# Attention with a conditioning token on one NeuronCore: P written whole and permuted on reading, three score rounds evacuated by VectorE, the last pair's P turned by TensorE

## The chip, the cores and the metric

One NeuronCore of a Trainium2 chip runs the kernel. The metric is the device time of the whole program in microseconds, the median of several runs; a profiled execution of the same program gives the trace.

## What is computed

The reference has a batch of 128 sequences of 128 tokens with 512 features, 16 heads of 32, and one conditioning vector per sequence. In short:

```python
q, k_word, v_word = split(x @ c_attn_w + c_attn_b, 3)
k = concat([cond @ uk_w.T + uk_b, k_word])      # 129 keys
v = concat([cond @ uv_w.T + uv_b, v_word])
scores = q @ k.T / sqrt(32)
scores = where(kj <= qi + 1, scores, -10000.0) + concat([0, attention_mask])
x = x + (softmax(scores) @ v) @ c_proj_w + c_proj_b
w = weight * cond / sqrt(512)                   # per sequence, 512 x 512
w = w * rsqrt(sum(w * w) + 1e-8)
x = x + reshape(w @ reshape(x, (512, 128)))
```

All of it is in 32-bit floating point. The conditioning key is the first key in the reference; the kernel keeps it as the last column (`IMG`).

## The kernel before, in words

The 128 sequences are taken in 64 pairs (`Pair`), two sequences (`b` is 0 or 1) at a time. Each engine has its own program, a list of instructions written out by a `step(p, back, ahead)` per pair, and semaphores tie the engines together. The order within an engine is the order in which `step` writes it; nothing is scheduled by a tool. Step p works on the scores of pair p, on attention output, projection and modulation of pair p-1 (`back`), and on the K and Q projections of pair p+1 (`ahead`).

Most products are made of three matmuls: an operand is split into a high part (`_hi`, rounded to the matrix format) and the remainder (`_lo`), and `three_products` adds high by high, high by low and low by high. ScalarE makes the high part, VectorE the low part by subtraction.

TensorE's step: `scores_and_v` (L765) makes the scores in four rounds of two units. A unit is four heads of one sequence: 12 matmuls on 32-row tiles, four beside each other, into the four banks of the PSUM tensor `att`. After each round it issues six matmuls of V (L759). A round writes the same columns of `att` as the round before, so TensorE waits for `s_kept`, the evacuation of the round before. Then come half of `project_k`, `attend` (L795, which waits for `p_placed`), the other half, `project_out`, `project_q` and `modulated`.

ScalarE's step evacuates each round from `att` into the SBUF tensor `S`, with the scale (L466). GpSimd then puts -10000 on the non-causal entries by an affine select (L361). VectorE adds the attention mask and takes the row maximum of each head in one operation (`row_max`, L548), ScalarE makes the exponential with the row sum (`exps`, L409), VectorE inverts the sum (L559), GpSimd multiplies by it (`normalize`, L318). The result P must then be turned, keys onto partitions: VectorE transposes blocks of 32x32 from `S` into `pB` (`transpose_blocks`, L566), and DMAs through DRAM move the blocks to their place. SP issues them: `place_p` (L254) writes four strips of 32 partitions, each to a permuted place in `p_blocks`, and `take_p` (L262) reads all of it into `pT` in one DMA.

VectorE makes `xT_lo` of the next pair at the start of its step (L510); GpSimd ends its step with `add_bias` (L329), which adds the projection's bias to x. After the last step the last pair's P still takes the way through DRAM, and then `attend`, `project_out` and `modulated` follow for it.

## Time and profile before

| | |
|---|---|
| median of 3 runs | 2269.9 us (2268.71 to 2276.1) |
| profiled execution, its own time | 2270.28 us |
| span of the profiled execution | 2268.5 us |
| mean granted TensorE clock | 0.991 |
| TensorE, VectorE, ScalarE, GpSimd busy | 98%, 81%, 68%, 51% |
| chain that ended last | TensorE 90%, DMA 4%, GpSimd 2%, VectorE 2% |
| mean busy share of the DMA engines | 0.6 to 0.7 in most of the span |

Busy shares are averages over the whole span, so they tell which engine is never idle, not what a wait costs. A timeline has one line for each run of like instructions, with its start, the time from its first start to its last end, and in brackets the idle time before it with what ended it. Matmuls overlap: the distance of two starts is what one costs, not its duration.

### The profile page before, as it was taken

What the parts mean: (1) busy time and instruction counts of PE and PEld (TensorE: products, weight loads), DVE (VectorE), ACT (ScalarE), POOL (GpSimd) and SP (SyncE); (2) the same over time, 40 slices, a digit from 0 to 9 for tenths busy, and PEclk for the clock granted to TensorE, in tenths of its full rate; (3) what the DMA queues carried; (4) which work ended last, traced back from release to release, by engine and by line L of the source; (5) the groups of instructions that cost most, each with busy time, mean ns of one, the idle gap of its engine ahead of it and who ended that gap; (6) DMA issues with size and microseconds to landing.
All of it is one profiled execution on the core that took longest, in us unless ns stands there. A gap on an engine that the chain in (4) does not pass through costs nothing.

```text
span 2268.5 us, 60851 instructions
## 1 busy us (share of the span) xinstructions
PE 2228.2 (98%) x22632; PEld 1977.9 (87%) x22632; DVE 1841.6 (81%) x6542; ACT 1537.9 (68%) x5654; POOL 1162.8 (51%) x976
## 2 busy tenths in 40 slices
PE   8999999999999999999999999999999999999996
PEld 7798898888888888988988988988988888889885
DVE  6888888888788888888888888888888888888883
ACT  6677676676676676776776766766766766766762
POOL 3554554554554545545545545545545545555452
PEclk9999999999999999999999999999999999999997
DMA  6666666766667666667667667567667666666663
GB/s 225 191 175 178 204 173 187 205 175 191 192 181 198 188 180 203 180 183 206 178 181 208 173 182 208 169 191 200 181 191 198 180 194 189 181 201 185 181 194 93
DMA packets 166713, 423.92 MB, mean 187 GB/s; under 512 B 15760, under 2 KB 32144, under 8 KB 149648
## 3 DMA queue, kind: packets, MB, share of 16 engines
q1 hardware_dynamic: 166416, 420.03, 64.1%
q8 instruction: 178, 2.92, 0.5%
q14 instruction: 119, 0.97, 0.1%
HBM read 251.93 MB, written 168.03 MB: 185 GB/s over the span
## 4 chain that ended last, share of the span: by engine, by line
PE 90%; DMA 4%; POOL 2%; DVE 2%; issue 1%; SPq 0%; ACT 0%; POOLq 0%; DVEq 0%
PE B L759 16%; PE A L721 10%; PE B L721 10%; PE B L723 10%; PE B L722 10%; PE A L723 10%; PE A L722 10%; PE att L784 9%; PE att L795 5%; DMA pT<-p_blocks 2%; POOL S L318 2%; DMA p_blocks<-pB 1%; DVE pB L566 1%; POOL yx L307 1%; DVE S L548 1%
## 5 line engine op out<-in xcount | busy, mean ns | idle before, releaser
L318 POOL TENSOR_TENSOR S<-S,rz 128x512 f32<-128x512 f32 x512 | 554.8, 1108 | 531.4 <-DVE rz L559 531.4
L409 ACT ACTIVATE S<-S,nmax 128x129 f32<-128x129 f32 x2048 | 794.5, 405 | 0.1
L548 DVE CUSTOM_DVE_ANT_0 S<-S,maskb 128x129 f32<-128x129 f32 x2048 | 622.9, 370 | 70.8 <-POOL S L361 70.2
L466 ACT ACTIVATE S<-att 128x1032 f32<-128x1032 f32 x256 | 265.9, 1039 | 563.5 <-PE att L784 563.5
L361 POOL TENSOR_SCALAR_AFFINE_SELECT S<-S 128x1024 f32<-128x1024 f32 x256 | 291.7, 1140 | 490.9 <-ACT S L466 490.9
L409 ACT ACTIVATION_READ_ACCUMULATOR S<-S,nmax 128x1 f32 x2048 | 415.3, 203 | 0.0
L566 DVE STREAM_TRANSPOSE pB<-S 128x2048 f32<-128x2048 f32 x128 | 295.2, 2307 | 78.9 <-POOL S L318 78.9
L721 PE MATMUL A<-yx_hi,l_hi 128*128 128x256 f32 x1024 | 288.8, 282 | 8.7 <-DVE yx_lo L510 8.7
L721 PE MATMUL A<-xT_hi,w_hi 128*128 128x256 f32 x1024 | 293.7, 287 | 0.5 <-DVE w_lo L510 0.5
L722 PE MATMUL A<-yx_lo,l_hi 128*128 128x256 f32 x1024 | 287.4, 281 | 0.0
L723 PE MATMUL A<-yx_hi,l_lo 128*128 128x256 f32 x1024 | 287.3, 281 | 0.0
L721 PE MATMUL B<-xT_hi,w_hi 128*128 128x256 f32 x1024 | 286.8, 280 | 0.0
L723 PE MATMUL B<-xT_hi,w_lo 128*128 128x256 f32 x1024 | 286.0, 279 | 0.0
L722 PE MATMUL A<-xT_lo,w_hi 128*128 128x256 f32 x1024 | 285.9, 279 | 0.0
L723 PE MATMUL A<-xT_hi,w_lo 128*128 128x256 f32 x1024 | 285.9, 279 | 0.0
L722 PE MATMUL B<-xT_lo,w_hi 128*128 128x256 f32 x1024 | 285.8, 279 | 0.0
L759 PE MATMUL B<-w_hi,xT_hi 128*128 128x512 f32 x512 | 230.3, 450 | 0.0
L594 DVE SCALAR_TENSOR_TENSOR aT_lo<-att,vimgT,aT_hi 128x128 fp32r<-128x128 f32 x512 | 144.2, 345 | 102.8 <-ACT aT_hi L496 102.8
L721 PE MATMUL B<-wp_hi,aT_hi 128*128 128x512 f32 x512 | 203.9, 398 | 5.0 <-DVE aT_lo L594 5.0
L721 PEld LDWEIGHTS A<-xT_hi,w_hi 128*128 128x128 f32 x1024 | 192.1, 188 | 15.9 <-issue 12.3
L759 PE MATMUL B<-w_lo,xT_hi 128*128 128x512 f32 x512 | 203.6, 398 | 0.0
L723 PE MATMUL B<-wp_hi,aT_lo 128*128 128x512 f32 x512 | 203.4, 397 | 0.0
(82 smaller groups left out, 5400.4 us busy)
## 6 DMA issues: line engine op xcount, KB each, us to landing
p_blocks<-pB SPq DMA_DIRECT2D x512, 256.0 KB, 4.1
pT<-p_blocks SPq DMA_DIRECT2D x128, 1024.0 KB, 5.9
xT<-in_xt SPq DMA_DIRECT2D x64, 512.0 KB, 5.0
xin<-in_x SPq DMA_DIRECT2D x64, 512.0 KB, 5.5
vrow<-v_rows SPq DMA_DIRECT2D x64, 512.0 KB, 4.1
out<-xb SPq DMA_DIRECT2D x64, 512.0 KB, 8.5
maskb<-in_mask SPq DMA_DIRECT2D x64, 128.0 KB, 8.5
S<-in_wqkv SPq DMA_DIRECT2D x4, 512.0 KB, 7.9
```

What stands on the lines that cost most here:

```text
L318: nc.gpsimd.tensor_tensor(s, s, rz[:, b, heads].unsqueeze(2).to_broadcast([P, HC, P]), ALU.mult).then_inc(norm_done, 1)
L361: nc.gpsimd.affine_select(out=s, in_=s, compare_op=ALU.is_ge, fill=mask_out, base=0, pattern=[[0, 8], [-1, P]], channel_multiplier=1)\
L409: last = nc.scalar.activation(S[b][:, h, :], S[b][:, h, :], ACT.Exp, bias=nmax[:, b, h:h + 1], accum_out=zsum[:, b, h:h + 1])
L466: nc.scalar.activation(S[n // 2][:, heads, :].rearrange("p (c j) k -> p j c k", c=2), scores[:, :, :, 0:KEYS], ACT.Copy, scale=QSCALE).the ...
L548: last = nc.vector.tensor_tensor_reduce(out=S[b][:, h, :], in0=S[b][:, h, :], in1=maskb[:, p.slot, b, :], scale=1.0, scalar=LOWEST, op0=AL ...
L566: nc.vector.transpose(pB[b][:].rearrange("p j h q -> p h j q"), S[b][:, :, 0:P]).then_inc(blocks_done, 1)
L594: last = nc.vector.scalar_tensor_tensor(out=aT_lo[:, b, c, :], in0=att[:, b, P * c:P * c + P], scalar=vimgT[:, p.batch() + b, c:c + 1], in ...
L721: nc.tensor.matmul(out_ap, l_h, r_h, start=(i == 0), stop=False)
L722: nc.tensor.matmul(out_ap, l_h, r_l, start=False, stop=False)
L723: last = nc.tensor.matmul(out_ap, l_l, r_h, start=False, stop=(i == n - 1))
L759: last = nc.tensor.matmul(B[:, b, :], left, right, start=(n == m == 0), stop=(n == NC - 1 and m == 2))
L784: last = nc.tensor.matmul(att[:, j, to], q[rows, c, b, :], k[rows, c, b, :], start=(m == 0), stop=(m == 2))
```

## The change

P's way. `place_p` becomes one DMA: `pB` goes into `p_blocks` as it stands, 8 KB a partition. `take_p` becomes four DMAs, one for each group of 32 target partitions, and these do the permutation. The wait for `av_done`, which protects `pT`, moves from `place_p` to `take_p`.

Score rounds. There are three rounds of 3, 3 and 2 units, with eight V matmuls behind each. VectorE evacuates them (`keep_scores`), multiplying by a tile `causal_scale`, which holds the scale or zero; the second round needs two instructions, as its units lie in two sequences. ScalarE's evacuations and GpSimd's affine selects are gone. GpSimd adds a tile `causal_floor` (0 or -10000) to the mask of the next pair instead (`floor_mask`), and takes over `xT_lo`. The row maxima wait for `s_kept` and `floor_done`.

The last pair. It isn't transposed by VectorE and doesn't go through DRAM: TensorE transposes P by an identity (`turn_p`, four heads at a time into two banks in turn), VectorE and ScalarE copy it to `pT` (`keep_turned`). `modulated` of the pair before moves behind the last output projection; the last pair's goes to other banks, with its own split operands, and its output is stored in two halves.

Smaller moves in VectorE's step: the second half of `q_lo` comes ahead of the second transpose, and V of sequence 1 ahead of `aT_lo` of sequence 1.

```diff
-    pblocks = [nc.dram_tensor(f"p_blocks{b}", [HC, HD, HC, H * HD], F32, kind="Internal").ap() for b in range(2)]
+    pblocks = [nc.dram_tensor(f"p_blocks{b}", [P, HC, H * HD], F32, kind="Internal").ap() for b in range(2)]
+        ROUNDS = (range(0, 3), range(3, 6), range(6, 8))
 # SP, place_p
                 if p.k:
+                    sp.wait_ge(p_placed[b], p.count(64, 0))
+                sp.dma_start(pblocks[b], pB[b][:].rearrange("p j h q -> p j (h q)")).then_inc(p_sent[b], 16)
+            def take_p(p, b):
+                sp.wait_ge(p_sent[b], p.count(16, 16))
+                if p.k:
                     sp.wait_ge(av_done, p.at(-1).count(2, b + 1))
-                    sp.wait_ge(p_placed[b], p.count(16, 0))
-                for i in range(HC):
-                    sp.dma_start(pblocks[b][:, :, i, :].rearrange("j a f -> a j f"),
-                                 pB[b][HD * i:HD * i + HD].rearrange("p j h q -> p j (h q)")).then_inc(p_sent[b], 16)
-            def take_p(p, b):
-                sp.wait_ge(p_sent[b], p.count(64, 64))
                 if p.k == 0:
                     sp.wait_ge(unit_done, DN + 1)
-                sp.dma_start(pT[b][:].rearrange("p i h q -> p i (h q)"),
-                             pblocks[b].rearrange("j a i f -> (j a) i f")).then_inc(p_placed[b], 16)
+                for j in range(HC):
+                    sp.dma_start(pT[b][HD * j:HD * j + HD].rearrange("a i h q -> a i (h q)"),
+                                 pblocks[b][:, j, :].rearrange("(i a) f -> a i f", i=HC)).then_inc(p_placed[b], 16)
 # GpSimd
+            def floor_mask(p):
+                pool.wait_ge(mask_loaded[p.slot], p.dma())
+                rows = maskb[:, p.slot, :, 0:P]
+                nc.gpsimd.tensor_tensor(rows, rows, causal_floor[:].unsqueeze(1).to_broadcast([P, 2, P]),
+                                        ALU.add).then_inc(floor_done, 1)
+            def keep_xT_lo(p):
+                pool.wait_ge(xhi_done, p.count(1, 1))
+                nc.gpsimd.tensor_tensor(xT_lo[:, p.slot], xT[:], xT_hi[:, p.slot].bitcast(F32),
+                                        ALU.subtract).then_inc(xlo_done, 1)
             def step(p, back, ahead):
-                for b in range(2):
-                    for g in range(2):
-                        pool.wait_ge(s_kept, p.count(4, 2 * b + g + 1))
-                        s = S[b][:, 8 * g:8 * g + 8, 0:P]
-                        nc.gpsimd.affine_select(out=s, in_=s, compare_op=ALU.is_ge, fill=mask_out, base=0,
-                                                pattern=[[0, 8], [-1, P]], channel_multiplier=1)\
-                            .then_inc(sel_done, 1)
+                if ahead:
+                    keep_xT_lo(p.at(1))
...
+                if ahead:
+                    floor_mask(p.at(1))
                 add_bias(p)
 # ScalarE, step
-                for n in range(4):
-                    act.wait_ge(s_done, p.count(4, n + 1))
-                    if back and n % 2 == 0:
-                        act.wait_ge(blocks_done, p.at(-1).count(2, n // 2 + 1))
...
-                    nc.scalar.activation(S[n // 2][:, heads, :].rearrange("p (c j) k -> p j c k", c=2),
-                                         scores[:, :, :, 0:KEYS], ACT.Copy, scale=QSCALE).then_inc(s_kept, 1)
 # VectorE
+            def keep_scores(p, r):
+                units = ROUNDS[r]
+                dve.wait_ge(s_done, p.count(3, r + 1))
...
+                for b in range(2):
+                    kept = [n for n in units if n // NC == b]
+                    if not kept:
+                        continue
+                    first, at = kept[0] % NC, kept[0] - units[0]
+                    scores = att[:, :, KPAD * at:KPAD * (at + len(kept))].rearrange("p j (c k) -> p j c k", k=KPAD)
+                    heads = slice(HC * first, HC * (first + len(kept)))
+                    nc.vector.tensor_tensor(
+                        S[b][:, heads, :].rearrange("p (c j) k -> p j c k", j=HC), scores[:, :, :, 0:KEYS],
+                        causal_scale[:].unsqueeze(1).unsqueeze(1).to_broadcast([P, HC, len(kept), KEYS]),
+                        ALU.mult).then_inc(s_kept, len(kept))
             def step(p, back, ahead):
-                if ahead:
-                    keep_xT_lo(p.at(1))
-                row_max(p, 0, 0)
-                row_max(p, 0, 1)
-                row_max(p, 1, 0)
-                row_max(p, 1, 1)
+                keep_scores(p, 0)
+                row_max(p, 0, 0, 6)
+                keep_scores(p, 1)
+                row_max(p, 0, 6, H)
+                keep_scores(p, 2)
+                row_max(p, 1, 0, H)
+                if not ahead:
+                    return last_step(p)
 # TensorE, scores_and_v
-                for n in range(4):
-                    b = n // 2
-                    if n:
-                        pe.wait_ge(s_kept, p.count(4, n))
+                for r, units in enumerate(ROUNDS):
+                    if r:
+                        pe.wait_ge(s_kept, p.count(8, units[0]))
...
-                    for _ in range(6):
+                    for _ in range(8):
                         next(v_steps, None)
 # TensorE, after the last step
+            def turn_p(p, b):
+                for c in range(NC):
+                    pe.wait_ge(norm_done, p.count(8, NC * b + c + 1))
+                    if b and c == 2:
+                        pe.wait_ge(turned_act, 1)
+                    elif b or c >= 2:
+                        pe.wait_ge(turned_dve, NC + 1 if b and c == 3 else NC * b + c - 1)
+                    for j in range(HC):
+                        last = transpose(turned_bank(b, c)[:, P * j:P * j + P], S[b][:, HC * c + j, 0:P])
+                    last.then_inc(turned, 1)
             run_pairs(step)
+            pe.wait_ge(ident_ready, 2)
+            turn_p(LAST, 0)
             pe.wait_ge(alo_done, LAST.at(-1).count(2, 2))
-            for b in range(2):
-                attend(LAST, b)
-            pe.wait_ge(out_done, LAST.at(-1).count(2, 2))
+            attend(LAST, 0)
+            turn_p(LAST, 1)
+            attend(LAST, 1)
             pe.wait_ge(x1_done, LAST.at(-1).count(2, 2))
             for b in range(2):
                 project_out(LAST, b)
-            modulated(LAST, A)
+            modulated(LAST.at(-1), A)
+            modulated(LAST, late, y_hi, y_lo)
```

GpSimd's order in one step of the middle of the program, before (names of tiles stand as output<-inputs):

```order
L361 AFFINE_SELECT S<-S 128x8x128 x4
L318 TENSOR_TENSOR S<-S,rz 128x4x128 x4
L307 TENSOR_TENSOR yx<-xb,ysc 128x4x128
L318 TENSOR_TENSOR S<-S,rz 128x4x128
L307 TENSOR_TENSOR yx<-xb,ysc 128x4x128
L318 TENSOR_TENSOR S<-S,rz 128x4x128 x3
L329 TENSOR_TENSOR xb<-xin,pbias 128x1024
```

The same step with the change:

```order
L354 TENSOR_TENSOR xT_lo<-xT,xT_hi 128x1024
L363 TENSOR_TENSOR S<-S,rz 128x4x128 x4
L347 TENSOR_TENSOR yx<-xb,ysc 128x4x128
L363 TENSOR_TENSOR S<-S,rz 128x4x128
L347 TENSOR_TENSOR yx<-xb,ysc 128x4x128
L363 TENSOR_TENSOR S<-S,rz 128x4x128 x3
L341 TENSOR_TENSOR maskb<-maskb,causal_floor 128x2x128
L374 TENSOR_TENSOR xb<-xin,pbias 128x1024
```

Four affine selects, one behind each round, are gone; one subtraction stands ahead of the first normalisation and one addition ahead of the bias.

VectorE's order at the end of the last step with the change, from the second maximum of the last pair to the end (`aT_lo` of the pair before first, then of the last pair; `k_lo` takes the last pair's `yx_lo`):

```order
L586 TENSOR_TENSOR v<-B,vrow 128x512
L621 RECIPROCAL rz<-zsum 128x16
L661 SCALAR_TENSOR_TENSOR aT_lo<-att,vimgT,aT_hi 128x128 x4
L635 TENSOR_TENSOR xb<-B,xb 128x512 x2
L644 COPY pT<-att 128x4x128 x2
L621 RECIPROCAL rz<-zsum 128x16
L644 COPY pT<-att 128x4x128 x3
L661 SCALAR_TENSOR_TENSOR aT_lo<-att,vimgT,aT_hi 128x128 x4
L644 COPY pT<-att 128x4x128
L559 TENSOR_TENSOR yx_lo<-yx,yx_hi 128x4x128 x2
```

No block transpose stands there any more; six copies of turned P have taken the place of two.

## Rows read from the trace of the kernel before

**Rows 1.** The page: busy us of each engine, share of the span, instructions.
```profile
PE 2228.2 (98%) x22632; PEld 1977.9 (87%) x22632; DVE 1841.6 (81%) x6542; ACT 1537.9 (68%) x5654; POOL 1162.8 (51%) x976
```

**Rows 2.** TensorE's timeline over one pair: start us, us, engine, line, operation, tiles.
```profile
1031.11 0.33 PE L784 MATMUL att<-k_hi,aT_hi 32*128 32x130 f32 x4
...
1031.38 0.28 PE L784 MATMUL att<-k_hi,aT_lo 32*128 32x130 f32 x4
...
1031.72 0.28 PE L784 MATMUL att<-k_hi,aT_lo 32*128 32x130 f32 x4
...
1032.26 0.40 PE L759 MATMUL B<-w_lo,xT_hi 128*128 128x512 f32 x1
...
1033.20 0.40 PE L759 MATMUL B<-w_hi,xT_lo 128*128 128x512 f32 x1
1033.52 0.33 PE L784 MATMUL att<-k_hi,aT_hi 32*128 32x130 f32 x4
...
1040.68 0.28 PE L721 MATMUL A<-xT_hi,w_hi 128*128 128x256 f32 x1
...
1043.60 1.95 PE L795 MATMUL att<-pT,v 128*32 128x128 f32 x64
...
1065.42 0.33 PE L784 MATMUL att<-k_hi,aT_hi 32*128 32x130 f32 x4
```

**Rows 3.** VectorE's timeline at the start of the same pair.
```profile
1031.21 1.13 DVE L586 SCALAR_TENSOR_TENSOR xb<-A,dnorm,xb 128x128 f32<-128x128 f32 x4 [0.17 <-PE A L723]
...
1034.57 0.29 DVE L548 CUSTOM_DVE_ANT_0 S<-S,maskb 128x129 f32<-128x129 f32 x1 [1.09 <-POOL S L361]
...
1034.79 0.29 DVE L548 CUSTOM_DVE_ANT_0 S<-S,maskb 128x129 f32<-128x129 f32 x1
...
1035.64 1.17 DVE L548 CUSTOM_DVE_ANT_0 S<-S,maskb 128x129 f32<-128x129 f32 x1
```

**Rows 4.** ScalarE's timeline in the same pair: first evacuation, first exponential.
```profile
1032.05 1.04 ACT L466 ACTIVATE S<-att 128x1032 f32<-128x1032 f32 x1 [4.70 <-PE att L784]
...
1040.23 0.39 ACT L409 ACTIVATE S<-S,nmax 128x129 f32<-128x129 f32 x1
```

**Rows 5.** GpSimd's timeline in the same pair.
```profile
1035.57 1.09 POOL L361 TENSOR_SCALAR_AFFINE_SELECT S<-S 128x1024 f32<-128x1024 f32 x1 [1.15 <-ACT S L466]
...
1061.18 2.41 POOL L329 TENSOR_TENSOR xb<-xin,pbias 128x1024 f32<-128x1024 f32 x1
```

**Rows 6.** SP's timeline in the same pair: issues of P's writes and of its read.
```profile
1029.28 2.84 SPq L254 DMA_DIRECT2D p_blocks<-pB  x4
...
1035.47 0.34 SPq L262 DMA_DIRECT2D pT<-p_blocks  x1
```

**Rows 7.** DMA issues of the whole span: KB each, median us from issue to landing.
```profile
p_blocks<-pB SPq DMA_DIRECT2D x512, 256.0 KB, 4.1
pT<-p_blocks SPq DMA_DIRECT2D x128, 1024.0 KB, 5.9
```

**Rows 8.** The chain that ended last, at the end of the span: start us, us, what.
```profile
2225.71 3.45 POOL S L318 x3
...
2243.39 1.94 PE att L795 x32
```

**Rows 9.** Windows at the end: busy us of each engine, then granted clock, DMA share, GB/s.
```profile
2253.10:2256.70 3.60, 0.00 (x0) 0.00 (x0) 1.98 (x3) 0.63 (x1) 1.42 (x1) 0.96 0.00 0
2256.70:2264.10 7.40, 7.29 (x48) 7.09 (x48) 1.15 (x5) 0.00 (x0) 0.00 (x0) 0.79 0.00 0
```

**Rows 10.** Groups by line, VectorE: count, busy us, mean ns, idle before.
```profile
L541 DVE TENSOR_TENSOR v<-B,vrow 128x512 f32<-128x512 f32 x128 | 87.5, 684 | 1.6 <-DMA vrow<-v_rows 1.4 <-issue 0.3
...
L510 DVE TENSOR_TENSOR xT_lo<-xT,xT_hi 128x1024 fp32r<-128x1024 f32 x64 | 79.1, 1235 | 8.7 <-ACT xT_hi L386 8.7
```

**Rows 11.** VectorE's timeline at the start of the program.
```profile
29.20 1.53 DVE L633 TENSOR_TENSOR vrow<-vrow,yx 128x512 f32<-128x512 f32 x1 [3.15 <-DMA yx<-in_uv_b]
```

**Rows 12.** ScalarE's timeline at the start: first evacuation of pair 0.
```profile
27.09 1.04 ACT L466 ACTIVATE S<-att 128x1032 f32<-128x1032 f32 x1 [1.00 <-PE att L784]
```

More of the change, by code:

```diff
@@ L290, in _ @@
             store(LAST.at(-1))
-            store(LAST)
+            for a in range(2):
+                cols = slice(2 * P * a, 2 * P * a + 2 * P)
+                sp.wait_ge(out_done, LAST.count(2, a + 1))
+                sp.dma_start(out_v[:, bass.ds(LAST.batch(), 2), cols],
+                             xb[:, LAST.slot, :, cols]).then_inc(stored[LAST.slot], 16)
             for n in range(2):
-                sp.wait_ge(stored[n], 16 * (PAIRS // 2))
+                sp.wait_ge(stored[n], 16 * (PAIRS // 2 + (n == LAST.slot)))
         @block.gpsimd
         def _(pool):
+            nc.gpsimd.memset(ident0[:], 0.0).then_inc(ident_ready, 1)
+            pool.wait_ge(ident_ready, 1)
+            nc.gpsimd.affine_select(out=ident[:], in_=ident0[:], compare_op=ALU.not_equal, fill=1.0, base=0,
+                                    pattern=[[-1, P]], channel_multiplier=1).then_inc(ident_ready, 1)
             nc.gpsimd.memset(maskb[:, :, :, IMG:KEYS], 0.0).then_inc(mask_zero, 1)
@@ L670, in step @@
                     return first_step(p)
-                if ahead:
-                    keep_xT_lo(p.at(1))
-                row_max(p, 0, 0)
-                row_max(p, 0, 1)
-                row_max(p, 1, 0)
-                row_max(p, 1, 1)
+                keep_scores(p, 0)
+                row_max(p, 0, 0, 6)
+                keep_scores(p, 1)
+                row_max(p, 0, 6, H)
+                keep_scores(p, 2)
+                row_max(p, 1, 0, H)
+                if not ahead:
+                    return last_step(p)
                 keep_v(p, 0)
@@ L696, in step @@
                     keep_q_lo(p.at(1), 0)
-                if back:
-                    transpose_blocks(p, 1)
-                if ahead:
                     keep_q_lo(p.at(1), 1)
+                transpose_blocks(p, 1)
                 if p.k == 1:
@@ L703, in step, with last_step, transpose @@
                 demodulate(p.at(-1), A)
-            run_pairs(step)
-            keep_aT_lo(LAST, 0)
-            keep_aT_lo(LAST, 1)
-            first_residual(LAST, 0)
-            first_residual(LAST, 1)
-            keep_yx_lo(LAST, 0)
-            keep_yx_lo(LAST, 1)
-            demodulate(LAST, A)
+            def last_step(p):
+                keep_v(p, 0)
+                keep_aT_lo(p.at(-1), 0)
+                keep_v(p, 1)
+                invert_sum(p, 0)
+                keep_aT_lo(p.at(-1), 1)
+                first_residual(p.at(-1), 0)
+                first_residual(p.at(-1), 1)
+                keep_turned(0, 0)
+                keep_turned(0, 1)
+                invert_sum(p, 1)
+                keep_turned(0, 2)
+                keep_turned(0, 3)
+                keep_turned(1, 1)
+                keep_aT_lo(p, 0)
+                keep_turned(1, 3)
+                keep_yx_lo(p.at(-1), 0)
+                keep_yx_lo(p.at(-1), 1)
+                keep_aT_lo(p, 1)
+                first_residual(p, 0)
+                first_residual(p, 1)
+                keep_yx_lo(p, 0, y_hi, y_lo)
+                keep_yx_lo(p, 1, y_hi, y_lo)
+                demodulate(p.at(-1), A)
+                demodulate(p, late)
+            run_pairs(step)
         @block.tensor
         def _(pe):
+            def transpose(out_ap, in_ap):
+                return nc.tensor.transpose(out_ap, in_ap, ident[:])
             def three_products(out_ap, lhs_rhs_pairs):
@@ L773, in scores_and_v @@
                     pe.wait_ge(alo_done, p.at(-2).count(2, 2))
-                for n in range(4):
-                    b = n // 2
-                    if n:
-                        pe.wait_ge(s_kept, p.count(4, n))
-                    for half in range(2):
-                        c = 2 * (n % 2) + half
-                        to = slice(KPAD * half, KPAD * half + KPAD)
+                for r, units in enumerate(ROUNDS):
+                    if r:
+                        pe.wait_ge(s_kept, p.count(8, units[0]))
+                    for n in units:
+                        b, c, at = n // NC, n % NC, n - units[0]
+                        to = slice(KPAD * at, KPAD * at + KPAD)
                         for m, (q, k) in enumerate(((q_hi, k_hi), (q_hi, k_lo), (q_lo, k_hi))):
@@ L810, in modulated @@
                         ((l_hi[:, c, d, :], l_lo[:, c, d, :]),
-                         (yx_hi[:, c].rearrange("p b l -> p (b l)"), yx_lo[:, c].rearrange("p b l -> p (b l)")))
-                        for c in range(NC)])
+                         (hi[:, c], lo[:, c])) for c in range(NC)])
                     if d % 2:
@@ L861, in step @@
                     project_k(p.at(1), 0)
[L862 removed]
+                pe.wait_ge(s_kept, p.count(8, 8))
                 if back:
```

103 lines of the change are left out of this document (70 added, 33 removed).

## The prediction

> **What bounds the kernel now.** I read the busy shares first: the reader is to see TensorE at 98%, the next engine, VectorE, at 81% [rows 1]. Then TensorE's timeline over one pair: score matmuls start at 1031.11 and those of the next pair at 1065.42, so a pair costs 34.31 us, and no row between carries a wait [rows 2]. Sixty-four such pairs are 2196 of the 2268.5 us; the rest is the start and the end. So a microsecond saved on VectorE, ScalarE or GpSimd inside a pair is worth nothing; what counts is what TensorE itself spends, what newly makes it wait, and the two ends.
>
> Inside the pair TensorE loses time without waiting. Four matmuls on 32-row tiles come every 0.11 us (1031.38 to 1031.72 is three such fours), a V matmul every 0.235 us (1032.26 to 1033.20 is four) [rows 2]. A round of six fours and six V matmuls should cost 6 x 0.113 + 6 x 0.235 = 2.09 us; the rows have 2.41 (1031.11 to 1033.52). Some 0.32 us a round go at the two changes between tiled and whole-array matmuls.
>
> The other engines' timelines give the margins: when VectorE is free at the start of a pair [rows 3], when ScalarE evacuates and begins the exponentials [rows 4], when GpSimd's last instruction runs [rows 5], how long P is under way [rows 6, 7]. At the end the chain of waits shows P of the last batch: GpSimd's last normalisation ends at 2229.16, TensorE uses it at 2243.39 [rows 8]; later, from 2253.1 to 2256.7, TensorE does nothing, and the last matmuls run at a granted clock of 0.79 [rows 9].
>
> **The change, part by part.** Times below count from the first score matmul of a pair (1031.11 is 0).
>
> *Three rounds for four.* A round of three units (nine fours) and eight V matmuls costs 2.41 + 3 x 0.113 + 2 x 0.235 = 3.22 us. Before, the four rounds took 9.57 (to 1040.68), the last therefore 9.57 - 3 x 2.41 = 2.34; the last of the change has two units and eight V matmuls, 2.34 + 0.47 = 2.81. So 2 x 3.22 + 2.81 = 9.25 against 9.57: **0.32 us a pair**. It is TensorE's own time and on the path.
>
> *Evacuation by VectorE.* Nothing in the trace evacuates 128x1548 on VectorE. Nearest are its 128x512 add out of PSUM at 684 ns and its 128x1024 subtract at 1235 [rows 10]: 1.076 ns an element, so 1.80 us for 1548 elements, 1.24 for 1032, 0.69 for 516. Lower bound 1.04/1032 of ScalarE's instruction [rows 4], 1.56 us; upper bound 2.7 us, if GpSimd held it as it holds a maximum, by 0.9 us (1.17 against 0.29 [rows 3]). I take 1.80, as it is the same operation with the same operands.
> Round 1: the last four starts at 0.61 + 3 x 0.113 = 0.95 and ends 0.28 later; before, ScalarE started 0.05 after that end [rows 2, 4]. So it can start at 1.28; VectorE is free, its four adds ended at 1032.34, 1.23 here [rows 3]. Done at 3.08; TensorE asks at 3.22. Margin 0.14.
> Round 2: matmuls from 3.22, evacuation possible from 4.50. In between VectorE does six row maxima, 0.22 us each when nothing holds them (1034.57 to 1034.79) [rows 3]: 3.1 to 4.4. Two evacuations, 0.69 + 1.24 less an overlap of 0.07, end at 6.36; TensorE asks at 6.44. Margin 0.08.
> Round 3 has no successor: ten maxima to about 8.6, the exponentials at about 8.9 (before: 1040.23, 9.12 [rows 4]), evacuation to 10.0, sixteen maxima to 13.5. TensorE wants the last of it before attention at 12.2 (12.49 less 0.32 [rows 2]).
> Both margins are thin, so I subtract 0.04 us a pair for handoffs that take longer, and get 0.28 for each of the 61 pairs between the first two and the last: **-17 us** (bounds 0 and -20).
>
> *What lets VectorE do it.* The affine selects leave GpSimd. In their shadow a maximum took 1.17 us instead of 0.29 (1035.64, select at 1035.57) [rows 3, 5]; there are four selects a pair, so about 3.5 us of VectorE, and with xT_lo (1.24) they pay for the 4.9 us of evacuations. ScalarE loses 4.2 us a pair, worth nothing by itself.
>
> *xT_lo and the mask on GpSimd.* The 128x1024 add there took 2.41 us [rows 5]; I take that for xT_lo and a quarter, 0.6, for the 256-element mask. They stand behind 1061.18: 1063.59, 1064.2, and xT_lo ends at 1066.6, 1.2 us into the next pair. The first maximum comes at 3.1, so cover of 1.9 us remains, and project_k needs xT_lo only at 9.25.
> The Trainium skill speaks against the evacuation part: TensorEngine Tiling (Array Packing), section PSUM Bottleneck, says that tiled matmuls move the limit to PSUM evacuation and that ScalarE and VectorE should share it. By that rule VectorE alone would be late; the margins above say that it just isn't. The sum by the margins is the one below; by the rule it would be that of the first rival, 2292.
>
> *P's route.* Before, four writes were issued from 1029.28 and the read at 1035.47, 6.2 us, plus 5.9 us to landing [rows 6, 7]: there at 1041.4, while attention starts at 1043.60 [rows 2]: 2.2 us of slack. Now one 1 MB write (5.9, the other 1 MB transfer's row) and four reads: three further issues at 0.7 us (2.84 for four [rows 6]) and a landing of 4.1 us [rows 7], 12.1 in all: the same within 0.2 us. Hidden, 0. Bounds: 1 us earlier (worth nothing) and the rival below. SP's issues stay at five a batch; the pair's load of x stands between them as before.
>
> *VectorE's and ScalarE's other moves* (q_lo ahead of the second transpose, V ahead of aT_lo) stay behind TensorE's waits by over 0.2 us: 0.
>
> *The last pair.* Before: last normalised chunk at 2229.16, then transpose, writes, read, and attention of the second batch at 2243.39: 14.2 us [rows 8]. Now four transposes (no row has one; by 24 matmuls of 256 columns in 2.92 us, 1040.68 to 1043.60 [rows 2], 0.12 us each, and twice that at half the clock), a 512-element copy of 0.69 us [rows 10] and another in its way: about 2 us. GpSimd's normalisation ends about 1 us earlier as no scaling stands in it. That is 13. Against it, 48 matmuls of modulated for the pair before move from the wait for P to behind the last output projection, 48 x 0.122 = 5.9 us at full clock; 3.6 us of idle time there [rows 9] take most of it, and the last 48, which took 7.4 us out of that idle time (2256.7 to 2264.1, clock 0.79 [rows 9]), follow without a pause and can gain 1.5. Net 0 to 3. **-13 us** (bounds -9 and -15). A granted clock of 0.79 means part of the time at 1.2 GHz instead of 2.4; the sparse transposes make that no better, which is why I don't take more.
>
> *The start.* VectorE is held for a row load until 29.20 and busy to 30.73 [rows 11]; only then can it evacuate round 1 of pair 0, which ScalarE began at 27.09 [rows 12]. Of these 3.6 us eight V matmuls instead of six hide a part, and 2 us remain on TensorE. Then xT_lo of pair 1 (2.4 us) stands on GpSimd where the first maxima run and can hold them, and GpSimd's refinement of the demodulation root falls on the six maxima of pair 1. I take 1.5 us for each. **+5 us** (bounds +2, the first alone, and +8, with 3 for each of the others).
>
> Sum: -17 - 13 + 5 = -25 on the profiled execution's 2270.3 us (span 2268.5), which is 0.4 above the median of the runs: **2245 us**.
>
> **The rivals.**
> *VectorE sets the rounds (slower).* If GpSimd's queue runs 2 us later than I have it, xT_lo falls on the six maxima ahead of round 2's evacuation, and one is held for 0.95 us (1.17 less 0.22) [rows 3]. TensorE then stands 0.87 us in front of its third round: 0.87 - 0.32 = 0.55 us a pair, +34; with the ends 2270 + 34 - 8 = 2292 us. It decides from a stall of 0.45 us a pair ((20 + 8)/61). For it: the thin margins. Against: 1.9 us of cover. This is also what the rule of the Trainium skill above would give.
> *The stalls eat the round.* Evacuations 15% dearer (0.27 us in round 1 over a margin of 0.14, 0.28 in round 2 over 0.08) give back 0.33 us a pair; only the ends remain: 2262 us.
> *The end gains nothing:* TensorE turns P at the low clock, the two banks serialise transposes and copies, and modulated comes later. Then 2258 us.
> *P arrives late.* If the four reads go one after the other, 4 x 4.1 in place of 2.1 + 4.1 us, they land 8 us later over 2.2 of slack; 6 us a pair, above 2600 us. DMA: Bandwidth & Descriptors in the Trainium skill, section Rules for kernel authors, says that transfers to disjoint partition halves serialise. Against it stands that the four 256 KB writes of before, each from 32 partitions, overlapped: all four and the wait took 6.2 us [rows 6].
> *The change does not do what it says:* the score phase keeps its 9.57 us as the changes of tiling cost per matmul and not per round; that too is 2262 us, and counted with the second.
>
> **How the numbers follow.** Forecast 0.66 (2234 to 2254); stalls eat the round 0.14; the end gains nothing 0.06; VectorE sets the rounds 0.09; P late 0.05. The range 2235 to 2262 leaves out the last two and the edges. A measurement of this kernel tells 0.3%, 6.8 us, from no change: faster is the forecast, the end without gain and half of the second: 0.79; within it 0.09; slower 0.12.
>
> **What would show it.** TensorE's score phase at about 9.3 us and a pair at 34.0; VectorE's evacuations at 1.80, 0.69 and 1.24 us with maxima of 0.29 us and none at 1.17; no wait of TensorE on them above 0.1 us; attention without waits for P; the last attention some 13 us earlier against the end of its normalisation. A pair at 34.3 or more, or a wait on the evacuation at each third round, would prove the first term wrong.

## The result, and the profile after

| | before | the change |
|---|---|---|
| median of the runs | 2269.31 us (2268.12 to 2276.1, 4 runs) | 2236.22 us (2235.48 to 2238.12, 4 runs) |
| ratio to before | | 0.9849, 95% interval 0.9829 to 0.987 |
| span of the profiled execution | 2268.5 us | 2233.7 us |
| start of the span to the first scores of pair 1 | 64.57 | 69.36 |
| pair 1 to the first scores of pair 63, the last | 2133.77 | 2110.60 |
| from there to the end | 70.17 | 53.74 |

The change is 33 us faster. Forecast were 2245 us and a range of 2235 to 2262; the measured time lies inside the range by 1.2 us only. The three stretches of the span gave +4.8, -23.2 and -16.4 us, together the 34.8 us between the spans; the forecast had +5, -17 and -13.

The busy shares of the page, after [rows 1] (PE is TensorE, PEld its weight loads, DVE VectorE, ACT ScalarE, POOL GpSimd; in timelines SPq is the queue of SP): TensorE stays the bound, at 99% of the span, VectorE has taken on 57 us, ScalarE lost 258 and GpSimd 99.
```profile
PE 2203.4 (99%) x22664; PEld 1977.8 (89%) x22664; DVE 1898.3 (85%) x6738; ACT 1280.1 (57%) x5400; POOL 1063.8 (48%) x854
```

**A pair.** TensorE's timeline of the changed kernel over one pair [rows 2]: start us, us, engine, line, operation, tiles.
```profile
1024.20 0.33 PE L872 MATMUL att<-k_hi,aT_hi 32*128 32x130 f32 x4
...
1027.41 0.34 PE L872 MATMUL att<-k_hi,aT_hi 32*128 32x130 f32 x4
...
1030.63 0.33 PE L872 MATMUL att<-k_hi,aT_hi 32*128 32x130 f32 x4
...
1033.19 0.40 PE L848 MATMUL B<-w_hi,xT_lo 128*128 128x512 f32 x1
1033.43 0.28 PE L810 MATMUL A<-xT_hi,w_hi 128*128 128x256 f32 x1
...
1036.35 1.95 PE L888 MATMUL att<-pT,v 128*32 128x128 f32 x64
...
1058.16 0.33 PE L872 MATMUL att<-k_hi,aT_hi 32*128 32x130 f32 x4
```
The rounds cost 3.21, 3.22 and 2.80 us, the score phase (all rounds with their V matmuls) 9.23 where it was 9.57, and the pair 33.96 where it was 34.31. Nothing between carries a wait. Averaged over the pairs that wait for nothing, the score phase fell from 9.575 to 9.225 us: practically the whole gain of a pair lies in it. The rows at 1033.19 and 1033.43 show what is not paid for: from the last V matmul to the first of the K projection, both on the whole array, the step is 0.24 us, as between two V matmuls, although operands and output are others.

VectorE's timeline over the same stretch [rows 3]:
```profile
1025.55 1.77 DVE L600 TENSOR_TENSOR S<-att,causal_scale 128x1548 f32<-128x1548 f32 x1
1027.46 0.29 DVE L610 CUSTOM_DVE_ANT_0 S<-S,maskb 128x129 f32<-128x129 f32 x1
1027.68 0.29 DVE L610 CUSTOM_DVE_ANT_0 S<-S,maskb 128x129 f32<-128x129 f32 x1
...
1028.74 1.83 DVE L600 TENSOR_TENSOR S<-att,causal_scale 128x516 f32<-128x516 f32 x2
...
1032.83 1.23 DVE L600 TENSOR_TENSOR S<-att,causal_scale 128x1032 f32<-128x1032 f32 x1
```
The first evacuation ends at 1027.32 and TensorE's second round starts at 1027.41; the second ends at 1030.57 and the third round starts at 1030.63. The margins are 0.09 and 0.06 us, and both hold. The maxima follow each other every 0.21 us, and none is held, that is, made longer by an instruction that GpSimd runs beside it: over the span their mean is 292 ns (370 before). ScalarE's first exponential comes 8.75 us into the pair (9.12 before [rows 4]):
```profile
1032.95 0.41 ACT L455 ACTIVATE S<-S,nmax 128x129 f32<-128x129 f32 x1 [12.50 <-DVE nmax L617]
```

GpSimd's timeline [rows 5] and SP's [rows 6], same stretch:
```profile
1019.97 0.63 POOL L341 TENSOR_TENSOR maskb<-maskb,causal_floor 128x256 f32<-128x256 f32 x1
1020.56 2.41 POOL L374 TENSOR_TENSOR xb<-xin,pbias 128x1024 f32<-128x1024 f32 x1
1022.93 2.38 POOL L354 TENSOR_TENSOR xT_lo<-xT,xT_hi 128x1024 fp32r<-128x1024 f32 x1
```
```profile
1022.65 0.34 SPq L269 DMA_DIRECT2D p_blocks<-pB  x1
...
1028.00 2.57 SPq L279 DMA_DIRECT2D pT<-p_blocks  x4
```
`xT_lo` ends at 1025.31, 2.1 us ahead of the first maximum. P's second batch is written at 1022.65 and read from 1028.00; its four reads landed 4.1, 4.6, 5.9 and 5.6 us after their issue, the last at 1035.7. Attention starts at 1036.35 with the first batch and needs the second some 0.9 us later. Over the whole span TensorE's matmuls waited 0.7 us for P, before 9.5, of which 6.8 were the last pair's.

**The end.** TensorE's transposes of P and the attention of the last pair [rows 8]:
```profile
2202.67 1.04 PE L804 MATMUL att<-ident,S 128*128 128x128 f32 x8
2204.31 1.22 PE L804 MATMUL att<-ident,S 128*128 128x128 f32 x8 [0.60 <-DVE pT L644]
2206.41 1.08 PE L888 MATMUL att<-pT,v 128*32 128x128 f32 x32 [0.88 <-DVE pT L644]
2207.42 1.09 PE L804 MATMUL att<-ident,S 128*128 128x128 f32 x8
2208.86 1.16 PE L804 MATMUL att<-ident,S 128*128 128x128 f32 x8 [0.34 <-ACT pT L545]
2211.55 1.08 PE L888 MATMUL att<-pT,v 128*32 128x128 f32 x32 [1.53 <-DVE pT L644]
```
GpSimd's last normalisation ends at 2209.03; attention of the second batch follows 2.5 us later, 14.2 before. The windows of the end [rows 9], busy us of each engine, then granted clock, DMA share, GB/s:
```profile
2204.00:2213.00 9.00, 5.94 (x90) 4.58 (x91) 5.82 (x13) 3.04 (x9) 7.02 (x6) 1.00 0.01 3
...
2218.30:2224.00 5.70, 5.70 (x50) 5.70 (x49) 3.02 (x7) 0.64 (x1) 1.42 (x1) 1.00 0.00 0
2224.00:2229.70 5.70, 5.70 (x49) 5.65 (x47) 2.25 (x8) 0.00 (x0) 0.00 (x0) 1.00 0.37 132
```
From 2212.6 on TensorE never stands, at a clock of 1.00; before it stood 3.6 us and ran the last 48 matmuls at 0.79.

**The start.** VectorE between the last evacuation of pair 0 and the end of its maxima [rows 11], and TensorE's first scores of pair 1:
```profile
39.62 1.23 DVE L600 TENSOR_TENSOR S<-att,causal_scale 128x1032 f32<-128x1032 f32 x1
44.17 0.69 DVE L688 TENSOR_TENSOR vrow<-vrow,A 128x512 f32<-128x512 f32 x1 [3.32 <-PE A L931]
...
48.31 0.17 DVE L617 TENSOR_SCALAR nmax<-pmax 128x16 f32<-128x16 f32 x1
```
```profile
69.36 0.48 PE L872 MATMUL att<-k_hi,aT_hi 32*128 32x130 f32 x4 [6.78 <-DVE aT_lo L577]
```
VectorE stands 3.32 us for a product of TensorE, with sixteen maxima behind it. Before, only eight stood there, and `nmax` came at 44.80.

### The profile page after: what moved, and what is told of

The parts are those of the page before. It is cut to its first block, busy times and chain, and to the rows that moved or that the text cites. A ratio compares the mean times of both kernels' runs of the same rounds, so it can differ in the third digit from the quotient of the medians.

```text
span 2233.7 us, 60796 instructions
## 1 busy us (share of the span) xinstructions
PE 2203.4 (99%) x22664; PEld 1977.8 (89%) x22664; DVE 1898.3 (85%) x6738; ACT 1280.1 (57%) x5400; POOL 1063.8 (48%) x854
## 4 chain that ended last, share of the span: by engine, by line
PE 93%; DVE 3%; DMA 2%; issue 1%; POOL 0%; SPq 0%; ACT 0%; DVEq 0%; POOLq 0%
PE B L848 16%; PE A L810 11%; PE B L812 11%; PE B L810 11%; PE B L811 11%; PE A L812 10%; PE A L811 10%; PE att L872 8%; PE att L888 5%; DVE S L610 1%; DVE S L600 1%; DMA yx<-in_uv_b 1%; DMA p_blocks<-pB 1%; DMA pT<-p_blocks 1%; POOL S L363 0%
## 5 line engine op out<-in xcount | busy, mean ns | idle before, releaser
L610 DVE CUSTOM_DVE_ANT_0 S<-S,maskb 128x129 f32<-128x129 f32 x2048 | 456.1, 292 | 18.4
L600 DVE TENSOR_TENSOR S<-att,causal_scale 128x1032 f32<-128x1032 f32 (+2 forms) x256 | 309.0, 1228 | 7.1
L628 DVE STREAM_TRANSPOSE pB<-S 128x2048 f32<-128x2048 f32 x126 | 290.1, 2302 | 7.2 <-POOL S L363 7.2
L812 PE MATMUL A<-yx_hi,l_lo 128*128 128x256 f32 x1008 | 281.8, 280 | 0.0
L810 PE MATMUL A<-yx_hi,l_hi 128*128 128x256 f32 x1008 | 281.5, 279 | 0.0
L811 PE MATMUL A<-yx_lo,l_hi 128*128 128x256 f32 x1008 | 281.3, 279 | 0.0
L848 PE MATMUL B<-w_lo,xT_hi 128*128 128x512 f32 x512 | 210.7, 411 | 0.0
L848 PE MATMUL B<-w_hi,xT_lo 128*128 128x512 f32 x512 | 210.6, 411 | 0.0
L848 PE MATMUL B<-w_hi,xT_hi 128*128 128x512 f32 x512 | 210.5, 411 | 0.0
L811 PE MATMUL B<-wp_lo,aT_hi 128*128 128x512 f32 x512 | 202.9, 396 | 0.0
```

Of the source, the lines that this page charges most:

```text
L600: nc.vector.tensor_tensor(S[b][:, heads, :].rearrange("p (c j) k -> p j c k", j=HC), scores[:, :, :, 0:KEYS], causal_scale[:].unsqueeze(1) ...
L610: last = nc.vector.tensor_tensor_reduce(out=S[b][:, h, :], in0=S[b][:, h, :], in1=maskb[:, p.slot, b, :], scale=1.0, scalar=LOWEST, op0=AL ...
L628: nc.vector.transpose(pB[b][:].rearrange("p j h q -> p h j q"), S[b][:, :, 0:P]).then_inc(blocks_done, 1)
L810: nc.tensor.matmul(out_ap, l_h, r_h, start=(i == 0), stop=False)
L811: nc.tensor.matmul(out_ap, l_h, r_l, start=False, stop=False)
L812: last = nc.tensor.matmul(out_ap, l_l, r_h, start=False, stop=(i == n - 1))
```

## The experiments

Each is the changed kernel with one edit, save the third, which edits the kernel before, and the last, which goes on from the one ahead of it. Ratios are to the kernel before, run beside it. In the diffs `...` marks code left out, and remarks behind # are not in the code.

**Is it the number of rounds?** The change with four rounds of two units:
```diff
-        ROUNDS = (range(0, 3), range(3, 6), range(6, 8))
+        ROUNDS = (range(0, 2), range(2, 4), range(4, 6), range(6, 8))
...
-                    for _ in range(8):
+                    for _ in range(6):
```


> The changed kernel with four rounds of two units and six V matmuls again; VectorE still evacuates, with four, five and six maxima between its evacuations so that none comes late. Theory (the gain in the pair is the removed change between tiled and whole-array matmuls, 0.35 us a round): the pair goes from 33.96 back to 34.31 us, so 62 x 0.35 = 22 us more, about 2258 us. Rival (the gain comes from taking the evacuation off ScalarE and the selects off GpSimd, however many rounds there are): the pair stays at 33.96, 2236 us.

Measured: 2265.2 us, ratio 0.9986 (0.9977 to 0.9995). A round costs 2.43 to 2.45 us, a pair 34.36: 0.40 more than with three rounds. The number of rounds decides, as the theory has it. The loss is 29 us where I gave 22 (29.9 between the profiled spans: 61 x 0.405 = 24.7 us, 3.1 in pair 1, which took 40.65 us for 37.51, and 2.0 as pair 1 starts later); why a round is 0.02 us dearer here than in the kernel before (2.41) I did not follow up.

**What does a change of tiling cost?** The change with one V matmul behind each of the first five fours of the third round, the same matmuls in all:
```diff
+                            if r == 2 and not (n == 7 and m == 2):
+                                next(v_steps, None)
```


> The changed kernel with a V matmul behind each of the first five fours of the third round, so five more changes to whole-array matmuls and back in every pair; no evacuation comes later than TensorE asks, since the ten maxima end later than the scores. Theory (a change and back costs 0.33 us whatever stands between): 5 x 0.33 = 1.65 us a pair, 63 pairs, 104 us more, about 2340 us. Rival (the loss belongs to the wait for the evacuation at a round's start, or to each matmul): the number of rounds and of matmuls is the same, 2236 us.

Measured: 2341.98 us, ratio 1.0335 (1.0318 to 1.0352). TensorE's timeline there:
```profile
1008.11 0.33 PE L872 MATMUL att<-k_hi,aT_hi 32*128 32x130 f32 x4
1008.37 0.51 PE L848 MATMUL B<-w_lo,xT_hi 128*128 128x512 f32 x1
1008.80 0.33 PE L872 MATMUL att<-k_lo,aT_hi 32*128 32x130 f32 x4
1009.07 0.49 PE L848 MATMUL B<-w_hi,xT_lo 128*128 128x512 f32 x1
```
A four and a V matmul take 0.69 us together, and 0.113 + 0.235 = 0.35 where their like follow them. A pair is 1.62 us longer for five more changes there and back: 0.32 us each. That is the price I had taken from the difference between 2.41 and 2.09 us. It is per change, not per matmul, and it is paid without any wait for an evacuation.

**Are three rounds enough by themselves?** The kernel before with three rounds alone: ScalarE evacuates, GpSimd selects behind it.
```diff
-                for n in range(4):
-                    act.wait_ge(s_done, p.count(4, n + 1))
+                for r, units in enumerate(ROUNDS):
+                    act.wait_ge(s_done, p.count(3, r + 1))
...
```


> The kernel before with one thing of the change: three rounds of 3, 3 and 2 units. ScalarE still evacuates, GpSimd still selects behind each evacuation, P keeps its old way. Theory A (the gain is TensorE's alone): the score phase is 0.32 us shorter, 61 pairs gain 20 us, about 2249 us. Theory B (the rounds need VectorE and the mask ahead of the evacuation): ScalarE's evacuations of 1548 elements with the selects behind them make the maxima and the exponentials later, TensorE waits in attention, in the residual's projections or at the third round, and the gain is given back: 2262 us or more, with waits of 0.3 us a pair or more in TensorE's rows.

Measured: 2338.22 us, ratio 1.0304 (1.0289 to 1.0319). The rounds are as short as in the change (3.22 and 3.21 us), yet a pair takes 35.49. ScalarE's first evacuation ends 2.8 us into the pair, earlier than VectorE's in the change (3.1), but the select behind it takes 1.55 us and VectorE's first maximum waits for it:
```profile
1028.38 0.30 DVE L555 CUSTOM_DVE_ANT_0 S<-S,maskb 128x129 f32<-128x129 f32 x1 [2.20 <-POOL S L363]
```
That is 4.6 us into the pair, which starts at 1023.81 (3.5 in the kernel before, 3.3 in the change). Two further maxima are held for 1.17 us each, ScalarE's first exponential comes 10.5 us into the pair and not 9.12 [rows 4], and TensorE pays behind it. What its matmuls and, below, its weight loads waited for over the span (us, times, longest):
```profile
PE B L728 <- DVE aT_lo L601: 29.3, 57, 2.6
PE A L728 <- DVE yx_lo L517: 26.5, 63, 4.9
...
PEld B L728 <- DVE v L548: 28.1, 61, 0.5
```
Theory B holds, at 2338 us where it said 2262 or more. By these rows it is the larger select between evacuation and maximum that makes three rounds a loss here, and not ScalarE's evacuation. That is argued from the rows: ScalarE's evacuation with the mask applied as in the change was not run.

**Does `xT_lo` have to leave VectorE?** The change with it back at the start of VectorE's step:
```diff
-                if ahead:
-                    keep_xT_lo(p.at(1))        # GpSimd's step
+                if ahead:
+                    keep_xT_lo(p.at(1))        # VectorE's step, ahead of keep_scores(p, 0)
```


> The changed kernel with xT_lo on VectorE again, first in its step, 1.22 us ahead of the first evacuation. Theory (VectorE's place at the start of the pair is full: evacuation of round 1 then starts at 2.3 instead of 1.35 us and ends at 4.1, TensorE asks at 3.2): TensorE stands 0.95 us in front of its second round, 62 pairs, 59 us more, about 2295 us. Rival (VectorE is 85% busy and absorbs it, since its later waits are longer): 2236 to 2240 us.

Measured: 2289.85 us, ratio 1.0102 (1.0086 to 1.0117). TensorE's waits, and one pair of its timeline:
```profile
PE att L872 <- DVE S L596: 53.6, 65, 3.2
```
```profile
1020.36 0.34 PE L872 MATMUL att<-k_hi,aT_hi 32*128 32x130 f32 x4 [0.82 <-DVE S L596]
...
1023.80 0.33 PE L872 MATMUL att<-k_hi,aT_hi 32*128 32x130 f32 x4 [0.15 <-DVE S L596]
```
The 1.22 us on VectorE ahead of the first evacuation cost 0.9 us a pair (34.8 to 34.9 for 33.96): beyond the margins they go onto TensorE's path. So VectorE does set the rounds when it is given a little more, as in the first rival, but by another way: there a held maximum made TensorE wait for the third round, here the work itself makes it wait, most of all for the second. That the time is near the rival's 2292 us is chance.

**Is P's new route worth anything?** The change with four permuting writes and one read:
```diff
-                sp.dma_start(pblocks[b], pB[b][:].rearrange("p j h q -> p j (h q)")).then_inc(p_sent[b], 16)
+                for i in range(HC):
+                    sp.dma_start(pblocks[b][:, :, i, :].rearrange("j a f -> a j f"),
+                                 pB[b][HD * i:HD * i + HD].rearrange("p j h q -> p j (h q)")).then_inc(p_sent[b], 16)
```


> The changed kernel with P's route through DRAM as before: four strided writes and one read for each sequence. Theory (hidden either way, 2 us of slack before attention): within 2 us of 2236. Rival (the route is a part of the gain, as one write issue is shorter than four): attention waits for P in each pair, 0.5 us or more, 2267 us or more.

Measured: 2241.15 us, ratio 0.9886 (0.9871 to 0.99). Neither: some 5 us. The usual pair is 33.96 as with the new route, but P comes late in some of them:
```profile
PE att L888 <- DMA pT<-p_blocks: 5.1, 10, 1.1
...
PEld att L888 <- DMA pT<-p_blocks: 9.8, 16, 1.4
```
From pair 1 to the last this costs 8 us in the profiled execution, 1.6 of them in pair 1. In these pairs the cover over P was thinner than my 2.2 us: my zero was wrong by these few microseconds for the old route beside three rounds.

**Where does the end's gain come from?** Two edits. First, the last pair's P through DRAM again, with `modulated` of the pair before back in its step:
```diff
-                if p.k == LAST.k:
-                    pe.wait_ge(turned_dve, NC + 2 * b)
...
-                if back and ahead:
+                if back:
                     modulated(p.at(-1), A)
...
-            turn_p(LAST, 0)
...
-            modulated(LAST.at(-1), A)
```


> The change as it stands, but the last pair sends P the way all other pairs do (VectorE's 32x32 transposes, one write, four reads), and the modulated matmuls of pair 62 stand again in front of the last attention. My theory: the last pair's own way is worth all that the end gained, 16.4 us (70.2 to 53.7 from the last pair's first score to the end of the span), so the end goes back to about 69 us and the time to about 2252 us. Rival: the end got shorter because of three rounds and of the store in two halves, the turn by TensorE is worth under 5 us; then about 2240 us.

Measured: 2252.33 us, ratio 0.9929 (0.9914 to 0.9944). From the last pair's first scores to the end are 69.96 us: the whole gain of the end, 16.2 us, hangs on these lines. Second, P turned by TensorE as in the change, but those 48 matmuls ahead of the turn:
```diff
-                if back and ahead:
+                if back:
                     modulated(p.at(-1), A)
...
-            modulated(LAST.at(-1), A)
             modulated(LAST, late, y_hi, y_lo)
```


> The change as it stands, P of the last pair turned by TensorE, but the 48 modulated matmuls of pair 62 stand ahead of the turn and not behind the last output projection (with the two subtractions on VectorE that they need). Theory: the 48 matmuls behind the last projection fill 3.7 us in which TensorE would wait for the last yx, and keep its clock up; in front of the turn they delay it by some 8 us, of which their own 5.7 us come off at the end: the time is 4 to 10 us longer, 2240 to 2246 us, and the granted clock of the last matmuls falls below 0.9. Rival: the place of these matmuls is worth nothing, the whole gain is the route without memory: 2236 us within 2.

Measured: 2246.5 us, ratio 0.99 (0.9885 to 0.9915). The turn starts at 2213.98 and not 2202.67, and the second batch's reciprocal, which VectorE issues behind the first copies, comes 11.15 us later (2215.83 for 2204.68). Of that 5.7 us come off at the end, but TensorE stands there again, and its clock falls:
```profile
2213.98 1.04 PE L804 MATMUL att<-ident,S 128*128 128x128 f32 x8
...
2233.25 0.39 PE L810 MATMUL att<-k_hi,l_hi 128*128 128x256 f32 x1 [3.67 <-DVE k_lo L559]
```
```profile
2233.20:2239.90 6.70, 6.65 (x43) 6.65 (x44) 3.19 (x12) 0.00 (x0) 0.00 (x0) 0.75 0.22 81
```
11.15 - 5.7 + 3.67 + 0.95 (6.65 for the last 48 in place of 5.7) = 10.1, of the 10.9 us between the two spans; from the last pair's first scores to the end the difference is 10.4. So with VectorE's order as it is, the place of the 48 matmuls is worth ten of the sixteen microseconds. How much of it is due to that order, which holds GpSimd's second batch back until the turn of the first, no run shows: a reciprocal ahead of the copies was not tried.

**What lost the start?** First three moves in pair 0. They take away the first and the third of the causes that I had forecast (the row load ahead of the first evacuation, GpSimd's refinement in pair 1) and give VectorE pair 0's own `xT_lo`; the second cause, `xT_lo` of pair 1 on GpSimd, stays:
```diff
+            keep_xT_lo(Pair(0))               # VectorE, from GpSimd
...
+                row_bias()                    # behind keep_scores(p, 2), from ahead of the step
                 make_vrow()
...
+                invert_demod_root()           # ahead of transpose_blocks(p, 1)
```


> The change with three moves in the first pair and none in the others: the subtraction on the row load that arrives at 29.2 us stands behind the first evacuation of pair 0 rather than ahead of it, VectorE makes the first xT_lo in place of GpSimd, and the inverse of the demodulation root stands ahead of the second block transpose. My theory: the 4.8 us that the start lost are these three (0.7 at the first weights, 1.2 at round 2 of pair 0, the rest at the refinement on GpSimd), and pair 1 starts near 65.5 us instead of 69.4: about 2232.5 us, below both kernels. Rival: the start is bound by its loads and by pair 0's longer chain of maxima, and the moves give less than 1 us: 2235.5 us or more.

Measured: 2236.11 us, ratio 0.9854 (0.9838 to 0.9871), and pair 1 starts at 69.20: nothing, and the rival's time holds. (Pair 1 itself took 36.60 us for 37.51, which later pairs gave back.) The first evacuation comes 3.5 us earlier (27.58), but the wait in front of the second batch's maxima only grows:
```profile
38.23 1.23 DVE L603 TENSOR_TENSOR S<-att,causal_scale 128x1032 f32<-128x1032 f32 x1
39.38 0.68 DVE L690 TENSOR_TENSOR vrow<-vrow,yx 128x512 f32<-128x512 f32 x1
44.03 0.69 DVE L695 TENSOR_TENSOR vrow<-vrow,A 128x512 f32<-128x512 f32 x1 [3.97 <-PE A L938]
```
So that wait was the next to go. Against the run ahead:
```diff
+                row_max(p, 1, 0, H)
                 row_bias()
                 make_vrow()
-                row_max(p, 1, 0, H)
...
+                    exps(p, 1, range(0, H // 2))
                     keep_image(VIMG, vimgT, uvbias)
+                    exps(p, 1, range(H // 2, H))
...
+                invert_sum(p, 1)
                 take_demod_sum()
-                invert_sum(p, 1)
```


> The start of pair 0 once more, on top of the three moves tried before: the sixteen maxima of the second batch stand ahead of the row bias and its two additions (which wait on TensorE until 44.0 us, 4 us in which VectorE stood idle with the maxima behind), the second batch's exponentials are made in halves with the image bias between them, and the second batch's reciprocal stands ahead of the demodulation sum. My theory: this chain, not TensorE and not GpSimd's additions, set the first scores of pair 1 at 69.2 to 69.4 us; without it TensorE's own projections set them, near 64.5 us as in the kernel before, and the time is about 2231.5 us, below both kernels. Rival: something behind the chain (GpSimd's normalisations, the load of P) is as late, and pair 1 starts after 68 us: 2235 us or more.

Measured: 2231.12 us, ratio 0.9832 (0.9818 to 0.9845); beside it


> The change itself, unaltered, on the same chip and in the same rounds, to measure the last start against: 2236 us within 2.

the change itself at 2236.4 us, ratio 0.9855 (0.9841 to 0.9869). VectorE's maxima now fill the wait, and TensorE starts pair 1 4.0 us earlier than in the change beside it (68.89), 4.5 earlier than in the change's first trace:
```profile
40.21 0.29 DVE L616 CUSTOM_DVE_ANT_0 S<-S,maskb 128x129 f32<-128x129 f32 x1 [0.57 <-DVE S L606]
...
43.83 0.69 DVE L693 TENSOR_TENSOR vrow<-vrow,yx 128x512 f32<-128x512 f32 x1
44.62 0.69 DVE L698 TENSOR_TENSOR vrow<-vrow,A 128x512 f32<-128x512 f32 x1
```
```profile
64.88 0.33 PE L882 MATMUL att<-k_hi,aT_hi 32*128 32x130 f32 x4 [3.84 <-DVE aT_lo L583]
```
64.88 is the 64.57 of before within 0.3: the start's whole loss is recovered. The time came out as expected, but not for the reason expected: the row shows that TensorE's own projections don't set the start of pair 1, as TensorE still stands 3.84 us there for VectorE's `aT_lo` (3.8 before). Of the 5.2 us between the two spans the start gave 4.0, and pair 1 itself 2.0 (35.50 us for 37.52); later pairs gave back a part. Which of the six moves are needed was not parted. This version has the lowest time of all, 5 us below the change and 38 below the kernel before.

## Why the prediction was right, and where it was not

The sign was right, the range held by 1.2 us, and the mechanism was the forecast one. The gain came out 8 us larger, out of two terms, the rounds and the last pair; the third, the start, had the right size by luck.

**Three rounds.** Forecast 0.28 us a pair and -17 us, measured 0.36 a pair, 61 x 0.357 = 21.8 us (usual pairs of 34.313 and 33.957), and 1.4 more as fewer pairs wait for P and pair 1 differs a little. The step that was mis-sized is "I subtract 0.04 us a pair for handoffs that take longer": both margins came out smaller than worked out (0.09 for 0.14, 0.06 for 0.08) and neither cost anything. A margin that is thin but positive in every pair costs nothing; I had charged the risk to the expected value instead of leaving it in the range. This step is 0.04 of the 0.08 us a pair that the forecast fell short of; the other 0.04, 0.32 against 0.36, is mostly rounding of steps read to a hundredth: over the usual pairs a four (four matmuls side by side on 32-row tiles) costs 0.112 us and a V matmul 0.2335, for 0.113 and 0.235. Summed over 61 pairs this took the term past its own bound of -20.

**VectorE's evacuations.** 1.77, 1.83 for two, and 1.23 us, for 1.80, 1.86 and 1.24: an operation with the same source was the right row. No maximum in the usual pair took 1.17. What the selects had cost VectorE was less than reckoned, 2.5 us a pair by the mean of its 32 maxima (370 against 292 ns), and not 3.5; the sum didn't use that figure. The page TensorEngine Tiling (Array Packing) of the Trainium skill, section PSUM Bottleneck, says that PSUM evacuation may become the bottleneck of tiled matmuls and wants it shared by ScalarE and VectorE. Here VectorE alone keeps up, by 0.06 us, so the trace doesn't need the rule; with 1.22 us more ahead of its evacuations it was late by 0.82 us, as the page warns. No run shares the evacuation between the two.

**P's route.** Forecast 0; no wait in the usual pair. DMA: Bandwidth & Descriptors in the Trainium skill, section Rules for kernel authors, says that transfers to disjoint partition halves serialise, as they share the same engines. The late-P rival made of it four full times of 4.1 us, 16.4 in all. In the trace the four reads of 256 KB, issued within 2.57 us, landed by 7.7 us after the first issue, each 0.8 to 1.8 us behind the one ahead of it. So the time from issue to landing isn't paid anew by each; whether the transfers follow each other or share the engines within it, these runs don't show. (By its own terms that rival was 10.2 us late, 16.4 for 6.2, and not 8.)

**The last pair.** Forecast -13, measured -16.4. The turn itself came out as reckoned: 2.5 us from the last normalisation to attention (forecast about 2), which gives 11.7, and the normalisation ends 1.75 us earlier in its pair (forecast 1). The step that was mis-sized is the balance behind it, "Net 0 to 3" against the gain: it was 3.0 in its favour (attention to the end of the span took 25.1 us before and 22.15 now, with 48 matmuls more). I priced the idle time and the last 48 matmuls and took the rest at the clock that it had; but without the long pauses TensorE's granted clock was 1.00 from the turn on, so the attention (1.94 to 1.08 us) and the output projection sped up too. "The sparse transposes make that no better" was wrong: through them, busy 5.94 of 9 us, the clock stood at 1.00, where in the kernel before it was 0.74 while P went through DRAM (2229 to 2243.4 us) and 0.50 behind that (2243.4 to 2247).

**The start.** Forecast +5, measured +4.8, but the three causes named were not the ones that counted. Without the first and the third, pair 1 started 0.2 us earlier, within what the change's own traces differ by (69.36 and 68.89). The second stayed in the last version, where a maximum was held for 2.46 us beside `xT_lo` of pair 1, and the start was recovered all the same. What failed is the choice of the path: I had gone through every instruction that became later, and not through the order of those behind a wait. Sixteen maxima in place of eight stood behind a product of TensorE.

**The rivals.** That VectorE sets the rounds came within 0.06 us of being so and happened, by another way, when `xT_lo` was put back. (Its price was added up wrongly: 2270 + 34 - 8 is 2296, not 2292.) Stalls, an end without gain, a late P and an edit without effect are ruled out by the rows above.

## What to carry to other kernels

When a matmul's tiling alternates, count the changes and not the matmuls: here each there-and-back cost 0.32 us, and grouping was worth only as much as the evacuating engine and the mask behind it could follow. Price a margin once, in the range, and look at what is queued behind every wait that a reorder makes longer. At the end of a kernel put independent matmuls where TensorE would pause: here they filled a pause of 3.67 us, and what followed them ran at a granted 1.00 in place of 0.75.

## What the runs showed of the hardware that was not expected

TensorE's clock at the end: after a pause of 3.67 us the last 48 matmuls ran at a granted 0.75 (2.4 GHz part of the time, 1.2 the rest) and took 6.65 us; without the pause 5.7 us at 1.00. Through the transposes, with pauses of 0.3 to 1.5 us between them, it stayed at 1.00.

A tiny instruction of VectorE was held at the start. The addition of 128x8 elements from two SBUF tiles takes 0.17 us alone; beside GpSimd's `xT_lo` (from 65.16 to 67.50) it took 1.45, on the path to pair 1's scores:
```profile
66.09 1.45 DVE L568 TENSOR_TENSOR k_lo<-kimgT,k_hi 128x8 fp32r<-128x8 f32 x1
67.46 1.65 DVE L577 SCALAR_TENSOR_TENSOR aT_lo<-B,biases,aT_hi 128x256 fp32r<-128x256 f32 x4
```
In the last version, where it starts 0.08 us ahead of GpSimd's `xT_lo` (62.86 and 62.94), it took 0.17. GPSIMD Engine Reference in the Trainium skill, section Key points, says that GpSimd shares its SBUF interfaces with VectorE and that instructions of VectorE with two SBUF inputs contend for them. The trace agrees, and shows that the hold lasts until GpSimd's instruction ends (67.54 and 67.50 here), however small VectorE's is.
